# Two layers of a transformer: two steps of the self attention's projection moved to other slots

## The edit

Two steps of self attention move; no instruction is added or taken away.

1. ScalarE's `split_high` of the queries stands in slot b + 2 instead of b + 3.
2. `norm` gets an argument `sooner`. For groups 1 to 15 the centring job stands three slots sooner, in b - 9 instead of b - 6. With b + 8 for the next group, this is slot b + 7 of the period instead of b + 2; b + 7 has had no projection job. The mean of squares (b - 4) and `apply_norm` (b - 2) stay. ScalarE reads the job in the slot behind it, b + 8 instead of b + 3.

By that the order on the two banks changes from q, qr, k, c, kr, m, o, v to c, q, qr, k, kr, m, o, v. Semaphore counts follow from the plan.

```diff
-                self.norm(("n", i), b - (6 if i < NG else 12 if i < NG + 4 else 13))
+                self.norm(("n", i), b - (6 if i < NG else 12 if i < NG + 4 else 13), 3 if 1 <= i < NG else 0)
...
-    def norm(self, which, s):
+    def norm(self, which, s, sooner=0):
         wait = 0 if self.copied_by_act(which) else 1
-        self.add(self.late, s, ("c", which))
+        self.add(self.late, s - sooner, ("c", which))
         self.add(self.late, s + 2 + wait, ("m", which))
         self.add(self.pool_norm, s + 4 + wait, which)
...
-            steps = {0: ((3, 0, split_high), (4, 0, split_mid), (5, 1, split_high), (7, 1, split_mid)),
+            steps = {0: ((2, 0, split_high), (4, 0, split_mid), (5, 1, split_high), (7, 1, split_mid)),
                      1: ((1, 0, split_high), (5, 0, split_mid), (4, 1, split_high), (6, 1, split_mid))}
```

## The program it belongs to

```python
x_norm = _ln(x, norm1_w) * (1 + sc_msa) + sh_msa          # per token: (x - mean) * rsqrt(var + eps)
q, k, v = (x_norm @ qkv_W) split in three; q, k = _apply_rope(q), _apply_rope(k)
a = softmax(where(mask, q k^T / sqrt(8), min)); self_out = (a v) @ attn_out_W
x = x + g_msa * self_out                                  # then cross attention, MLP, a second layer
```

## Baseline

| | us |
|---|---|
| median of 3 runs | 1233.65 |
| lowest, highest | 1225.09, 1235.43 |
| the profiled execution, whole | 1229.72 |
| its span, first to last instruction | 1227.9 |
| self attention, slots 0 to 127 (from its first exponential to the first of the cross attention) | 88.2 to 469.6 |

### One profiled run, no edit

One profiled execution on the slowest core, in us unless ns is written; L12 is line 12 of the kernel. 1 busy time (PEld: TensorE's weight loads), 2 busy tenths in 40 slices (PEclk: granted clock), 3 DMA queues, 4 the chain that ended last, 5 costly groups with the idle time before them and its releaser, 6 DMA issues.

```text
span 1227.9 us, 42336 instructions
## 1 busy us (share of the span) xinstructions
PE 1077.5 (88%) x16226; PEld 616.0 (50%) x16226; DVE 827.2 (67%) x2195; ACT 849.3 (69%) x1527; POOL 854.1 (70%) x1804
## 2 busy tenths in 40 slices
PE   5768988898889888989988898999998999999987
PEld 4435444444444445545554563444444565665655
DVE  4347777787876877878888774222325887887875
ACT  2236566656665668878888768878885887876765
POOL 2467767767777767877887634667887887787741
PEclk9779999999998999989999869999998999998998
DMA  6755555655555456666766640000304676777661
GB/s 164 174 105 99 99 99 96 110 98 91 96 95 101 84 78 104 102 100 102 113 103 102 105 65 3 1 1 1 54 14 72 108 126 116 123 118 121 110 114 32
DMA packets 165018, 110.40 MB, mean 90 GB/s; under 512 B 42553, under 2 KB 164434, under 8 KB 164818
## 3 DMA queue, kind: packets, MB, share of 16 engines
q1 hardware_dynamic: 161744, 105.97, 51.1%
q10 hardware_dynamic: 3074, 1.72, 0.5%
HBM read 9.71 MB, written 4.19 MB: 11 GB/s over the span
## 4 chain that ended last, share of the span: by engine, by line
PE 37%; POOL 20%; issue 11%; ACT 11%; SPq 8%; DMA 7%; DVE 4%; ACTq 1%; POOLq 0%; DVEq 0%
SPq L1004 7%; DMA stacks<-mt 7%; PE ps_po L535 6%; ACT p L812 5%; PE ps_st L514 4%; PE ps_st L547 4%; PE ps_pj L416 4%; PE ps_po L556 4%; POOL whole L907 3%; PE ps_nat L486 3%; POOL parts L908 3%; PE ps_pj L411 3%; PE ps_pj L433 3%; POOL ht L939 2%; PE ps_pj L424 2%
## 5 line engine op out<-in xcount | busy, mean ns | idle before, releaser
L619 DVE TENSOR_REDUCE negmax<-ps_nat 128x8 f32<-128x616 f32 (+1 forms) x384 | 360.0, 937 | 71.7 <-PE ps_nat L486 61.3
L812 ACT ACTIVATE p<-ps_st 128x1024 f32<-128x1024 f32 (+1 forms) x256 | 261.1, 1020 | 204.1 <-PE ps_st L514 203.3
L535 PE MATMUL ps_po<-p,vz 77*32 77x128 f32 (+1 forms) x6144 | 259.3, 289 | 3.4 <-ACT p L812 2.1
L514 PE MATMUL ps_st<-stacks 64*77 64x128 bf16 (+1 forms) x3072 | 158.9, 224 | 40.0 <-DMA stacks<-mt 29.7
L812 ACT ACTIVATE p<-ps_st,key_bias 77x1024 f32<-77x1024 f32 x128 | 141.9, 1109 | 50.6 <-PE ps_st L514 49.4
L535 PEld LDWEIGHTS ps_po<-p,vz 77*32 77x32 f32 (+1 forms) x6144 | 151.4, 112 | 43.3 <-issue 7.4
L896 POOL TENSOR_TENSOR ot<-vv,den 128x128 f32<-128x128 f32 x192 | 87.7, 457 | 116.8 <-ACT den L800 109.9
L486 PEld LDWEIGHTS ps_nat<-stacks 64*128 64x128 bf16 x3072 | 79.3, 97 | 137.5 <-issue 124.1
L486 PE MATMUL ps_nat<-stacks 64*128 64x77 bf16 (+1 forms) x3072 | 135.6, 210 | 9.9 <-DVE negmax L619 7.4
L907 POOL TENSOR_TENSOR whole<-whole,parts 128x512 f32<-128x512 f32 x96 | 98.8, 1029 | 61.3 <-ACT parts L747 61.2
L514 PEld LDWEIGHTS ps_st<-stacks 64*77 64x77 bf16 (+1 forms) x3072 | 108.4, 111 | 54.4 <-ACT p L812 28.8
(11 more groups left out here) (149 smaller groups left out, 2141.7 us busy)
## 6 DMA issues: line engine op xcount, KB each, us to landing
stacks<-parts SPq DMA_DIRECT2D x512, 128.0 KB, 3.2
stacks<-parts SPq DMA_DIRECT2D x256, 77.0 KB, 2.8
stacks<-mt SPq DMA_DIRECT2D x192, 32.0 KB, 2.8
p<-in_x_dram SPq DMA_DIRECT2D x16, 256.0 KB
out_dram<-part SPq DMA_DIRECT2D x16, 256.0 KB, 2.3
ot<-in_ctx_dram SPq DMA_DIRECT2D x8, 154.0 KB
gated<-in_ctx_dram SPq DMA_DIRECT2D x8, 154.0 KB
stacks<-in_L_xcond_adaLN_W_dram SPq DMA_DIRECT2D x1, 576.0 KB, 4.2
```

The source lines that it names most:

```text
L514: m = t.matmul(c.ps_st[h][0:nk, S * g:S * g + S], kst[half(h), par, at, nk * j:nk * j + nk], qst[half(h), par, at, S * j:S * j + S], start ...
L535: m = t.matmul(c.ps_po[step % 2][32 * g:32 * g + 32, S * p:S * p + S], c.vz[0:nk, i % 2, step % G, g, at:at + 32], c.p[0:nk, hh, S * g:S * ...
L619: v.tensor_reduce(c.negmax[:, step % 2, :].rearrange("p (h q g) -> p h q g", h=2, q=2)[:, :, p, :], c.nat_pair[:].rearrange("p (h n) -> p ...
L812: a.activation(c.p[0:nk, 2 * p:2 * p + 2, :].rearrange("p h n -> p (h n)"), c.st_pair[0:nk, :], ACT.Exp, bias=bias).then_inc(exped, 1)
```

## Measured

New time over old: 0.9638, so faster.

The changed kernel took 1186.79 us (median of 5 runs, 1184.91 to 1197.59) against 1233.65 (5 runs, 1225.09 to 1237.74) for the kernel before: ratio 0.9638, 95% interval 0.9593 to 0.9684. (The ratios are estimated from all the runs, so they differ a little from the quotient of two medians, here 0.9620.) On a second chip it was 1190.71 against 1227.2 (0.9706, 0.9671 to 0.9742), and there once more 1190.32 against 1228.29 (0.9705, 0.9662 to 0.9749). The profiled execution took 1197.59 (span 1195.8), 32.1 less than the profiled one of before.

A forecast was written before the change was run, and what follows sets the result against it. No engine was full, so TensorE's work plus four waits set the self-attention period. Savings of 29.4, 1.2, 0.4 and 2.4 total 33.4 us, from 1229.72 to 1196.3; with scatter 1198, range 1188 to 1211.

The forecast's parts named there:

- The wait that was named: Self attention: GpSimd's subtraction waits 3.96 us for ScalarE's first part in each of 12 full periods; forecast under 0.4.
- the 1.69, 0.66 and 0.40: TensorE's waits per self-attention period: 1.69 and 0.40 for GpSimd's split of the maxima, 0.66 for ScalarE's exponential; all to go.
- the new idle of 0.55: TensorE's remaining waits for VectorE per new period: 0.25 at r 3, 0.05 at r 4/5, 0.26 at r 7.
- TensorE's own work of 20.93: TensorE's busy time in one steady self-attention period, taken as unchanged: 20.93 us of 23.94.
- the forecast's no-change rival: Centring's square delays the rotated query projection, taking back all 2.45 a period: 1226 to 1234 us, chance 0.05.
- 2.4 for the loading stage: Input loading: centring sooner takes ScalarE's copy and square off the path to the next queries, saving 2.4 us.
- The upper bound given, 5: Most the loading stage could save, 5 us, as the same pattern stands there once more, one group before.
- The twelve full periods of the sum: Steady self attention: 12 full periods, each 2.45 us shorter, 21.5 instead of 23.94, saving 29.4 us.
- the period that ends with them: The period before the twelve full ones: same moves without the deepest wait, saving 1.2 us (0 to 2.4).
- 0.4 was put as gained: The period after the twelve full ones, where GpSimd's wait is 1.2 instead of 3.96: 0.4 us saved.
- The offset for scatter: Whole kernel: half of the 3.9 us by which the earlier median exceeded its profiled execution, added to 1196.3.
- The clock rival: Self attention: denser TensorE work ends two low-clock stretches, saving 3.6 us more: 1194 us, chance 0.08.

The follow-up runs named there:

- e1: Kernel before with only ScalarE's first part of the queries one slot sooner, centring unmoved: 1204.30 us, ratio 0.9813.
- e2: Kernel before with only the centring three slots sooner, the queries' first part unmoved: 1203.93 us, ratio 0.9809.
- e5: Changed kernel with the centring two slots sooner instead of three, beside the query projection: 1202.59 us, ratio 0.9776.
- e7: Changed kernel with VectorE's output additions behind its maxima and its copy of the turned maxima ahead of the jobs: 1184.75 us, run again 1186.18.
- e6: Changed kernel with VectorE adding the output projection behind the slot's maxima in self attention: 1185.4 us, ratio 0.965.
- e3: Changed kernel with the centring sooner only from group 4 and the first part only from group 3: 1199.21 us, ratio 0.9772.
- e8: Kernel before with the centring three slots sooner for groups 1 to 3 alone: 1225.78 us against 1228.29.
- e4: Changed kernel with ScalarE's first part of the queries one more slot sooner, in front of GpSimd's addition: 1213.24 us, ratio 0.9863.
- a3: Changed kernel again, unaltered, on a chip where the kernel before took 1228.29: 1190.32 us, ratio 0.9705.

## Looking back

### Why the prediction was right, and where it was off

**The steady period was right in mechanism and nearly in size.** The wait that was named (GpSimd for ScalarE's first part) fell from 3.96 to 0.17, and the 1.69, 0.66 and 0.40 that were to go are gone. e1, e2 and e5 take the parts away one by one, and each period came out within 0.3 of what the waits say. The period is 21.22 instead of 21.5, 2.72 saved instead of 2.45, 3.2 more over 12 periods. Of the two numbers behind 21.5 the new idle of 0.55 was right in its total: e7, which takes it away, is 0.59 shorter. Its parts came out less well, and that they add up so closely is luck (0.33 at r 7's masks for the 0.26 forecast, 0.14 at r 3 for 0.25, and 0.10 at r 1, which was not forecast, for 0.05 at r 5, which did not come). What was off is the other one, TensorE's own work of 20.93: it is at most 20.63, as e7 shows, because short waits between pipelined products are counted as busy (the 0.14 at r 3 is one). The centring was also given two lengths, 0.96 in one place and 0.9 in another; e1 against the changed kernel shows 0.85. That VectorE would be late next is shown by e6 and e7, which change its order alone. The centring's square, the forecast's no-change rival, came with 0.6 to spare, as the 0.5 counted.

**The term that was mis-sized is the start.** The sum had 2.4 for the loading stage. The first exponential came 7.0 sooner. Of the earlier trace rows only TensorE's stop of 2.7 was counted. But ScalarE took the centred group at 61.28, 4.4 after TensorE had ended it, because four DMA issues stood ahead of it (the 2.68 of idle time in the first row holds them in part); moved three slots up, copy and square come before those issues, TensorE's mean follows them sooner, and the root is 6.5 sooner. The upper bound given, 5, was too low as well. e3's time agrees with that size, e8's does not; that it is the centring that does it, the traces of both show.

**The rest.** The twelve full periods of the sum are slots 4 to 99. They gave 35.8 in the profiled pair, where 29.4 was put: 12 x 2.72 is 32.6, and most of the rest is time at the low clock that the kernel before had there (0.88 in slots 92 to 99, which took 27.9, against 1.00 and 23.0). Slots 0 to 3 gave 0.6, where 1.2 was put for the period that ends with them. Slots 100 to 127 lost 2.4, where 0.4 was put as gained; the changed kernel's clock was 0.94 there, that of before 0.98. With the start that is 41.0, against 33.4. 9.8 of it was lost again behind slot 128, so that the 32.1 of the pair stands near the 33.4 by two errors of opposite sign, which is luck. The medians differ by 46.9 in the first set of runs and by 36.5 and 38.0 on the second chip; why by so much more in the first is not shown.

**The offset for scatter was a mistake.** Half of 3.9 was added because the median of before lay above its profiled execution. For the changed kernel it lay 10.8 below. 1198 was 11 too high, and 1186.8 lies 1.2 under the low end of the range, while the second chip's 1190 is inside.

**The clock rival** did not come as told. Slots 8 to 95 ran at 1.00 in all three profiled executions of the changed kernel, where the kernel before had 0.99 and 0.98. But low-clock stretches stand at slots 104 to 119 (0.96 and 0.84) and in the cross attention, and slots 100 to 127 ran at 0.94, 0.92 and 0.94, against 0.98 and 0.94 before. By the Trainium skill, TensorE: Matmul & The Clock Gate, "What's actually happening", activity releases the clock. The traces do not tie the slow stretches of before to its waits: e8 had the 3.96 twelve times and periods of 23.9, as the kernel before, and ran slots 8 to 95 at 1.00.

**What stays open.** From slot 128 to the last exponential, the kernel before took 745.8 and 747.2, e8 745.1, e1, e2 and e4 747.5 to 748.1. The changed kernel took 755.7, 750.5 and 755.0, e7 751.3 and 756.0, e5 755.9, but e3 and e6, with periods as short, 747.5 and 747.0. So a faster self attention does not force a loss, but the kernel before never showed one. Where it comes, it is mostly time at the low clock, and not always in the same place: in the changed kernel's first profiled execution and in e7's second it lies in the first cross attention (292.79 and 289.52, both at 0.90), in a3 and e5 in the second, for a3 so:

```profile
896.40:1184.46 288.06, 262.20 (x4508) 171.07 (x4512) 214.92 (x611) 213.73 (x402) 200.38 (x485) 0.91 0.63 104
```

This took 279.10 at 0.95 in the kernel before, while a3's first cross attention took 281.10 at 0.93, as there. What makes such a stretch fall, and whether it depends on when the cross attention begins, was not settled.

### What to carry to other kernels

Where engines walk through fixed slots, write one period as its bounding engine's own work plus its marked waits; the sum then tells what a move can give at most, and moves that cure the same wait must not be added. Put a job where the bounding engine waits for a dependency chain, and put a step in the first slot in which its input is already there: one slot earlier it holds up what stands behind it. Look at what else the moved instruction leaves, above all a queue of DMA issues in the loading stage.

### What was not expected of the hardware

The busy time of TensorE for one and the same work of a period was 20.63, 20.65, 20.66, 20.78, 20.85 and 21.12 in the kernels of this study. It holds pieces of waiting between pipelined products, so a floor read from it is up to 0.5 in 21 too high. And the time of one kernel goes with its mean granted clock: 0.015 of it went with 12.7 us in the first set of runs. It does not tell everything: in a3 two executions at 0.954 took 1186.93 and 1195.45.
